# The front of a scan's first block moved into the last blocks of the stage before

## What was changed

Block 0's front leaves `order`. Its pieces are issued inside the steps of the last five shared units: the input products of chunk c in unit LB-4+c, the convolution in two halves, SiLU, the x projection and two rate products in the last unit. The rate steps (Abs, Exp, Ln; grouped by function), two "sp" pieces of VectorE and of GpSimd, the loads of the small weights, of block 0's rows and of the first four spread B rows are issued ahead of the barrier. The output weights load behind it. To have a place, the scan's tiles are laid over memory that the routed units have left (their second weight slot, raw weights and output rows); sizes stay. The last block's closing (SiLU, residual, moments, root, normal, turn, copies, stores) leaves stage 2 and is put among block 0's "f" pieces of the gate in `order`.

```diff
+        front_pe = {**{(LB - 4 + c, 3): [("in", 0, c)] for c in range(4)}, (LB, 5): [("xp", 0, 0)], (LB, 7): [("dt", 0, 0), ("dt", 0, 1)]}
+        front_act = {**{(LB - 4 + c, 4): [("in", 0, c)] for c in range(4)}, **{(LB - 3 + c, 3): [("si1", 0, c)] for c in range(4)}, (LB, 6): [("xp", 0, 0)]}
+        front_dve = {**{(LB - 4 + c, 5): [("cva", 0, c)] for c in range(4)}, **{(LB - 3 + c, 2): [("cvb", 0, c)] for c in range(4)}}
...
+                if u == NU + 2:
+                    sp_front(e, "weights")
...
+                    if k == 0:
+                        sp_front(e, "rows")
+                    if k == NB - 2:
+                        sp_front(e, "spread")
...
+                if n == 15:
+                    pool_front(e)
+            pool_c(e, [("sp", 0, 0), ("sp", 0, 1)])
...
-            silu(NB - 1)
             for c in range(2):
-                closed(NB - 2, c)
-            root(NB - 1)
-            for c in range(2):
-                closed(NB - 1, c)
+                closed(e, NB - 2, c)
+            act_steps(e)
...
-            k = NB - 1
-            weighted(k, 1)
+                dve_c(e, front_dve.get((u, it), ()))
+            weighted(NB - 1, 1)
+            dve_scales(e)
             out(NUN - 1)
-            residual(k)
-            moments2(k)
-            normal(k)
+            dve_rates(e)
+            dve_c(e, [("sp", 0, 0), ("sp", 0, 1)])
...
         def scan_pieces():
-            for c in range(4):
-                yield ("in", 0, c), 2.0
-                yield ("cv", 0, c), 2.8
-            yield ("si", 0, 0), 5.0
-            yield ("xp", 0, 0), 4.0
-            for c in range(2):
-                yield ("dt", 0, c), 1.0
-                yield ("da", 0, c), 1.0
-                yield ("sp", 0, c), 6.0
             for blk in range(NB):
...
+        CLOSE = [(), ("cs",), ("cr",), ("cq",), ("cn",), ("cx", "cc"), (), ()]
+
         def gate_pieces():
             for blk in range(NB):
                 yield ("split", blk, 0), 1.0
...
                     if i:
                         yield ("fh", blk, i - 1), 0.0
+                    for kind in CLOSE[i] if blk == 0 else ():
+                        yield (kind, 0, 0), 0.0
...
+        def act_steps(e):
+
+            for i in range(2):
+                e.wait_ge(*q_dt.at(i, 0))
+                if i == 0:
+                    e.wait_ge(s_split, 4 * NU)
+                e.activation(dt[:, i, :], wk("dt", 0, i)[:], ACT.Abs).then_inc(c_sp.sem, 1)
+            e.wait_ge(s_wc, 16 * 8)
+            e.activation(al1[:], al1[:], ACT.Exp).then_inc(s_al, 1)
+            for i in range(2):
+                e.wait_ge(*c_sp0.at(f"ab{i}"))
+                e.activation(dt[:, i, :], dt[:, i, :], ACT.Exp, scale=-1.0).then_inc(c_sp.sem, 1)
+            for i in range(2):
+                e.wait_ge(*c_sp0.at(f"ex{i}"))
+                e.activation(dt[:, i, :], dt[:, i, :], ACT.Ln, bias=1.0).then_inc(c_sp.sem, 1)
...
+            else:
+                e.wait_ge(s_yo[0], 16 * len(range(0, NU, 2)))
+                e.wait_ge(s_yo[1], 16 * len(range(1, NU, 2)))
+                e.wait_ge(*c_xd.at(0, 0))
+                e.dma_start(bcd[0], xd[0:32, :]).then_inc(s_bcd, 16)
+                e.wait_ge(s_bcd, 16)
+                for n in range(4):
+                    spread_b(e, n)
...
+            for n in range(4):
+                e.dma_start(WH[n][:].bitcast(F32), fhd[n]).then_inc(s_wh[n], 16)
+                if n < 2:
+                    spread_c(n)
+            e.dma_start(ow[:], opT.rearrange("(k p) e -> p k e", p=P)).then_inc(s_wc, 16)
...
+                elif kind == "cr":
+                    residual(e, NB - 1)
+                    moments2(e, NB - 1)
+                elif kind == "cn":
+                    normal(e, NB - 1)
+                    e.wait_ge(s_wc, 16 * 9)
+                    e.tensor_scalar(ow[:], ow[:], 0.5, None, ALU.mult).then_inc(s_neg, 1)
...
+                if kind == "cx":
+                    for c in range(2):
+                        closed_turned(e, NB - 1, c)
```

More of the change, by code:

```diff
@@ L954, in program @@
         WB.append([sbt("W1h1", [P, 2, 1024], FR), sbt("W1l1", [P, 2, 1024], FR), sbt("W2h1", [P, 8, D], FR), sbt("W2l1", [P, 8, D], FR)])
+        free_rows = at[0]
         raw = [sbt(f"raw{i}", [P, 2048]) for i in range(2)]
+        YO = [sbt(f"YO{i}", [P, 4, D]) for i in range(2)]
+        free_end = at[0]
         HF = [sbt(f"HF{i}", [P, 512]) for i in range(2)]
@@ L962, in program @@
         B2U.append(sbt("B2U1", [P, 1, D]))
-        YO = [sbt(f"YO{i}", [P, 4, D]) for i in range(2)]
-        ACC = [sbt(f"ACC{i}", [P, 4, D]) for i in range(3)]
         NG = 12
         GA = [(sbt(f"ya{i}", [P, D]), sbt(f"yb{i}", [P, D])) for i in range(NG)]
-        xr = [(sbt(f"xr{i}", [P, 4, D]), sbt(f"sr{i}", [P, 4, D])) for i in range(2)]
-        xo = [sbt(f"xo{i}", [P, 4, D]) for i in range(2)]
-        xt = [sbt(f"xt{i}", [P, 2, 512]) for i in range(2)]
+        ACC, xr, xo, xt = [None] * 3, [], [], []
+        for i in (0, 2):
+            ACC[i] = sbt(f"ACC{i}", [P, 4, D])
+        for i in range(2):
+            if i:
+                close_at = at[0]
+                ACC[1] = sbt("ACC1", [P, 4, D])
+            xr.append((sbt(f"xr{i}", [P, 4, D]), sbt(f"sr{i}", [P, 4, D])))
+            xo.append(sbt(f"xo{i}", [P, 4, D]))
+            xt.append(sbt(f"xt{i}", [P, 2, 512]))
+        close_end = at[0]
         s_xr, s_yo, s_x2 = [sem(f"s_xr{i}") for i in range(2)], [sem(f"s_yo{i}") for i in range(2)], sem("s_x2")
@@ L994, in program @@
         for q in range(len(steps) + LAG):
-            for key in ([("h", q)] if q < len(steps) else []) + turned_halves(q):
+            for key in ([("h", q)] if q < len(steps) else []) + turned_halves(q) + front_pe.get(divmod(q, 8), []):
                 wuse[key] = len(wuse)
-        for k in (NB - 2, NB - 1):
-            for c in range(2):
-                wuse["x", k, c] = len(wuse)
+        for c in range(2):
+            wuse["x", NB - 2, c] = len(wuse)
         wkeys = list(wuse)
@@ L1003, in wbank, with bank_free, await_bank, xbank @@
             return pb[wuse[key] % 4]
-        def await_bank(e, *key):
-            if wuse[key] < 4:
-                return
+        def bank_free(*key):
             was, k, *c = wkeys[wuse[key] - 4]
             if was == "h":
[L1011 to L1015, removed]
+                return s_hf, k + 1
+            if was == "t":
+                return s_xtl, 2 * k + c[0] + 1
+            if was == "x":
+                return f_xt, 2 * k + c[0] + 1
+            return c_in.at(f"hist{c[0]}", 0) if was == "in" else c_xd.at(0, 0) if was == "xp" else v_sp.at(c[0], 0)
+        def await_bank(e, *key):
+            if wuse[key] >= 4:
+                e.wait_ge(*bank_free(*key))
+        def xbank(k, c):
+            return wk("cx", 0, c) if k == NB - 1 else wbank("x", k, c)
         def obank(u):
@@ L1083, in pool_units, with silu, root, closed @@
                 e.indirect_dma_start(GA[i][1][:], None, yg[:, :], off(sl2, n)).then_inc(s_ga[n // 4 % 3], 16)
+                if n == 15:
+                    pool_front(e)
+            pool_c(e, [("sp", 0, 0), ("sp", 0, 1)])
+        def silu(e, k):
+            e.wait_ge(s_yoc, 2 * (NU + k) + 2)
+            e.activation(ACC[k % 3][:], ACC[k % 3][:], ACT.Silu).then_inc(f_silu, 1)
+        def root(e, k):
+            e.wait_ge(f_var, k + 1)
+            e.activation(rstd[:, 4 * k:4 * k + 4], rstd[:, 4 * k:4 * k + 4], ACT.Sqrt).then_inc(f_std, 1)
+        def closed(e, k, c):
+            e.wait_ge(f_tp, 2 * k + c + 1)
+            if k >= 2:
+                e.wait_ge(s_xnd[k % 2], 16 * (k // 2))
+            e.activation(xt[k % 2][:, c, :], xbank(k, c)[:], ACT.Copy).then_inc(f_xt, 1)
         def act_units(e):
@@ L1121, in act_units, with residual, moments2, normal @@
                 for kind, k, c in turned_halves(q):
-                    rows_high(k, c) if kind == "t" else closed(k, c)
+                    rows_high(k, c) if kind == "t" else closed(e, k, c)
                 k = u - NU - 1
                 if 0 <= k < NB - 1 and it == 2:
-                    silu(k)
+                    silu(e, k)
                 if 0 <= k < NB - 1 and it == 5:
-                    root(k)
-            silu(NB - 1)
+                    root(e, k)
+                act_c(e, front_act.get((u, it), ()))
             for c in range(2):
-                closed(NB - 2, c)
-            root(NB - 1)
-            for c in range(2):
-                closed(NB - 1, c)
+                closed(e, NB - 2, c)
+            act_steps(e)
+        def residual(e, k):
+            A = ACC[k % 3]
+            e.wait_ge(f_silu, k + 1)
+            e.wait_ge(s_xr[k % 2], 32 * (k // 2 + 1))
+            e.tensor_tensor(A[:], A[:], xr[k % 2][1][:], ALU.mult).then_inc(f_mul, 1)
+            e.wait_ge(f_mul, k + 1)
+            e.tensor_tensor(A[:], A[:], xr[k % 2][0][:], ALU.add).then_inc(f_x2, 1)
+        def moments2(e, k):
+            A = ACC[k % 3]
```

(177 more changed lines are left out.)

126 lines of the change are left out of this document (44 added, 82 removed).

## The program it belongs to

```python
# layer 0, the end: shared expert plus two routed ones, then residual and norm
out = silu(xf @ Ws1 + bs1) @ Ws2 + bs2
for e in range(E):
    h = silu(xf @ We1[e] + be1[e]) @ We2[e] + be2[e]
    out = out + w[:, None] * h
x = x + s * silu(out)
xn = layernorm(x)
# layer 1, the scan
xc, z = split(einsum('btd,ed->bte', xn, in_proj_w))
xs = silu(conv4(xc) + conv_b)
x_dbl = einsum('bti,oi->bto', xs, x_proj_w)          # 16 rates, 16 B, 16 C
dt = softplus(einsum('btr,ir->bti', x_dbl[..., :16], dt_proj_w) + dt_proj_b)
a = exp(dt[..., None] * A); u = dt[..., None] * Bv[:, :, None, :] * xs[..., None]
h = scan(a, u)                                        # h = a h + u along t
y = (einsum('btis,bts->bti', h, C) + xs * D_skip) * silu(z)
s = einsum('bti,di->btd', y, out_proj_w)
# the gate beside it, on the same xn
g = silu(w1 xn) * (w2 xn); g = gelu(h1 g); g = gelu(h2 g); g = silu(w3 g)
x = x + s * g
```

## Baseline

| what | before |
|---|---|
| device time, median of 3 | 2926.68 us |
| profiled execution, its own time | 2930.19 us |
| its span | 2928.4 us |
| PE, DVE, ACT, POOL busy | 90%, 71%, 57%, 42% of the span |
| last second-layer product of the shared expert ends | 1287.3 us |
| first of stage 3's loads is issued | 1303.0 us |
| first scan instruction (L1682) starts | 1385.7 us |
| last scan instruction starts | 2906.2 us |
| granted clock, 1300 to 1319 us and 1319 to 1358 us | 0.50 and 0.78 |

### Its profile

How to read it: one execution, slowest core, us unless ns; L and a number is a source line. 1 busy time by engine, 2 the same in 40 slices (tenths; PEclk the granted TensorE clock), 3 DMA queues, 4 the chain that set the end, 5 groups by cost and what they waited for, 6 DMA issues and landing times.

```text
span 2928.4 us, 37939 instructions
## 1 busy us (share of the span) xinstructions
PE 2634.3 (90%) x13202; PEld 1991.0 (68%) x13202; DVE 2090.1 (71%) x2883; ACT 1659.0 (57%) x2779; POOL 1217.1 (42%) x754
## 2 busy tenths in 40 slices
PE   7999989999999997967988989989889899898798
PEld 5998889899999986854545546646556556465465
DVE  6776556566666645654798888887887878878867
ACT  5554444444444445644756667567556755666554
POOL 2225543000000023202656657656466566565565
PEclk9999999999999998988999989989999999899899
DMA  4553333444444443432544535535445444444353
GB/s 145 184 187 123 142 139 107 143 135 146 150 147 136 144 130 110 137 122 86 167 132 148 176 126 181 168 131 172 135 136 184 142 158 160 137 159 147 119 174 121
DMA packets 221852, 423.69 MB, mean 145 GB/s; under 512 B 24641, under 2 KB 105153, under 8 KB 221650
## 3 DMA queue, kind: packets, MB, share of 16 engines
q1 hardware_dynamic: 215506, 404.27, 41.5%
q0 software_dynamic: 6144, 16.79, 1.8%
HBM read 343.91 MB, written 77.07 MB: 144 GB/s over the span
## 4 chain that ended last, share of the span: by engine, by line
PE 29%; DVE 12%; issue 6%; ACT 6%; POOL 1%; POOLq 0%; DVEq 0%; ACTq 0%
PE pb L1832 9%; DVE pb L1682 6%; PE pb L1913 6%; PE pb L1908 5%; DVE xs L1659 2%; PE pb L1861 2%; PE pb L1876 2%; DVE UU L1686 2%; PE pb L1934 1%; PE pb L1890 1%; PE pb L1844 1%; ACT L1774 1%; PE pb L1895 1%; PE pb L1856 1%; DVE tg L1706 1%
## 5 line engine op out<-in xcount | busy, mean ns | idle before, releaser
L1614 POOL TENSOR_TENSOR UU<-dx,BB 128x1024 f32<-128x1024 f32 x256 | 614.5, 2407 | 482.2 <-PE pb L1832 481.9
L1832 PE MATMUL pb<-UU,ident 128*128 128x512 f32 x1024 | 493.8, 613 | 2.3 <-DVE UU L1686 2.3
L1774 ACT ACTIVATE pb<-dt,al 128x512 f32<-128x512 f32 x512 | 347.5, 689 | 122.3 <-DVE UU L1686 114.0
L1207 DVE TENSOR_TENSOR HL<-HF,HH 128x512 fp32r<-128x512 f32 x248 | 171.3, 691 | 310.1 <-ACT HH L1120 292.1
L1686 DVE TENSOR_TENSOR UU<-pb,CC 128x512 f32<-128x512 f32 x512 | 354.0, 691 | 41.1 <-DMA CC<-bcd 5.7
L1116 ACT ACTIVATE HF<-pb,BU 128x512 f32<-128x512 f32 x248 | 170.9, 689 | 350.1 <-PE pb L1277 301.0
L1682 DVE TENSOR_TENSOR_SCAN pb<-pb,hs,UU 128x512 f32<-128x512 f32 x256 | 328.5, 1283 | 51.3 <-ACT pb L1774 41.8
L1682 DVE TENSOR_TENSOR_SCAN pb<-pb,UU 128x512 f32<-128x512 f32 x256 | 313.1, 1223 | 60.6 <-ACT pb L1774 56.6
L1832 PEld LDWEIGHTS pb<-UU,ident 128*128 128x128 f32 x1024 | 196.1, 196 | 223.9 <-issue 188.4
L1908 PE MATMUL pb<-HAh,WH 128*128 128x512 f32 x1024 | 315.7, 447 | 31.8 <-ACT tg L1800 9.6
L1082 POOL DMA_INDIRECT ya<-yg,sl x32 | 32.6, 1018 | 641.7 <-DMA yg<-YO 562.2
(11 more groups left out here) (282 smaller groups left out, 5196.1 us busy)
## 6 DMA issues: line engine op xcount, KB each, us to landing
WH<-fhd SPq DMA_DIRECT2D x176, 512.0 KB, 3.3
BB<-bcd SPq DMA_DIRECT2D x256, 256.0 KB, 4.7
CC<-bcd SPq DMA_DIRECT2D x256, 256.0 KB, 4.8
raw<-in_w1a SPq DMA_DIRECT2D x23, 1024.0 KB, 5.1
raw<-in_w2a SPq DMA_DIRECT2D x23, 1024.0 KB, 7.8
xg<-zt SPq DMA_DIRECT2D x23, 512.0 KB, 5.8
TM<-xg SPq DMA_DIRECT2D x23, 512.0 KB, 8.7
yg<-YO SPq DMA_DIRECT2D x23, 512.0 KB, 3.1
```

What stands on the lines that cost most here:

```text
L1207: e.tensor_tensor(HH[q % 4][1][:], HF[q % 2][:], HH[q % 4][0][:].bitcast(F32), ALU.subtract).then_inc(s_hl, 1)
L1614: e.tensor_tensor(ubuf(n)[:], dx[:, 2 * p:2 * p + 2, :], BB[n % 4][:].rearrange("p (a m) -> p a m", a=1).to_broadcast([P, 2, 512]), ALU.mu ...
L1774: e.activation(abank(n, c)[:], dt[:, 2 * p + c, :], ACT.Exp, scale=al1[:, 2 * p + c, s:s + 1]).then_inc(c_a.sem, 1)
L1832: t = e.matmul(pb[3 + c][:], ident[:], ubuf(n)[:, c, :], start=(s == 0), stop=(s == 15))
```

## Measured

Faster: a run takes 1.7% less time than it did.

The changed kernel takes 2876.03 us (median of 8 runs, 2874.0 to 2880.96) against 2927.25 us before (8 runs); the ratio is 0.9831, 95% interval 0.9816 to 0.9846, so it is 1.7% faster.

The account below looks back on a forecast made before the run. In the 99 us stretch nothing was bound by throughput; among the scan steps TensorE was nearest to a bound. -81 + 16 + 32 + 3 = -30 us gave 2897 us, 8 in 10 between 2868 and 2920 us.

Parts of the forecast that it names:

- The shortened stretch: Between the shared expert's last second-layer product and the first scan: 99 us, 18 us left, first scan 81 us sooner.
- The expert's steps: In the shared expert's steps, TensorE busy 87.5 of 90 us: the front's products lengthen them by about 16 us.
- The gate's displaced work: Among the scan steps: 38.5 us of TensorE's gate chunks from beside the old front now fall there, charged 32 us.
- The closing beside the gate: The last block's closing, put beside the gate, adds some 3 us of waits.
- The other side: Strongest way to a slower kernel, by stalls, gate, closing and barrier: near 2937 us; slower by over 0.5% had chance 0.08.
- stalls in the expert's steps: Part of the other side: in-order engines stall on the inserted pieces, 1 us in each of about 15 expert steps.
- the gate's full price: Part of the other side: the gate's displaced work costs its full 43 us among the scan steps.
- a longer barrier: Part of the other side: the barrier ahead of the scans still waits 10 us longer for the spread rows.
- the closing's hold-up: Part of the other side: the closing holds up the scan, 15 us more.

## Afterwards

### Why the prediction was right, and which terms were mis-sized

The prediction was 2897 us, between 2868 and 2920 us, faster; measured were 2876.03 us against 2927.25 us before, a ratio of 0.9831. The main cause is the stretch from the shared expert's last product to the first scan, 98.4 us before and 18.3 us after. The largest part of it, some 37 us, was not work but the order of work: block 0's front (its input products, convolution, x projection and rates) stood between the gate's first pieces in every engine's fixed order. In the kernel before, with the gate's pieces put behind the front and nothing else changed, the front took 33.4 instead of 70.8 us, and the time fell by a ratio of 0.9885, about two thirds of the whole gain. Moving the early loads and the last block's closing (its SiLU, residual, moments, normalized rows and turn) alone took 17.7 us off the stretch (ratio 0.9941). Hiding the front inside the expert's steps took another 19.9 us off it and made those steps 11.5 us longer: with the front behind the expert's last product, but ahead of the gate, the ratio was 0.9855. Some 5 of the 80 us belong to none of these runs alone.

- **The shortened stretch.** Forecast: 81 us sooner, 18 us left, by taking the closing, the loads and the front out of it. Measured: 80.1 us sooner, 18.3 us left. The front as a chain of pieces going through the engines in order was the right reading; that it was a 33 us chain, tangled with the gate's pieces, the forecast did not say and did not need, since it took the whole front away.
- **The expert's steps.** Forecast: 16 us longer. Measured: 8.4 us in one pair of profiles and 11.4 in the other (766.4 to 774.8, 761.1 to 772.5). The forecast took the input products' duration, 2.6 us a chunk, from a stretch at a granted clock of 0.78. Inside the steps, at 1.00, one takes 1.88 us; all of the front's products come to 4 x 1.88 + 3.63 + 1.98 = 13.1 us, and some of that fills TensorE's idle time: before, it was busy 87.5 of 90 us there, and after the change 117.30 of 117.30 us.
- **The gate's displaced work.** The gate's products that had run beside the old front were to lengthen the scans by 32 us, as if these were nearly bound by TensorE. This term was mis-sized most. In the two kernels that have that work among the scans and the closing elsewhere (the gate put behind the front; the closing back ahead of the barrier), the first block took 183.9 and 185.0 us, 184.7 us before: 8 us more TensorE work (157.5 to 165.4 us in the first of them) took no time, so a busy share of 85% left room for it. About two thirds of the displaced products fell into the later blocks. These took 8 to 12 us more together; how much of that is the gate's is open, since a kernel with the front back among the gate's pieces, and so with before's interleaving, took 8.9 us more there too.
- **The closing beside the gate.** Forecast: 3 us of waits. Measured: with the closing back ahead of the barrier the first block took 185.0 instead of 195.7 to 199.0 us, so it costs 11 to 14 us among the scans, with 1 to 2 us in that from the scaling of the output weights behind it; it saves 10.0 us ahead of them. Moving it brought nothing that can be measured: ratio 0.9825 with it back, 0.9831 with it moved. The forecast looked at waits and left out that the scans run on VectorE, which does most of the closing.
- **The other side** was put at 2937 us, by stalls in the expert's steps, the gate's full price and a longer barrier. That figure does not follow from its terms: with the forecast's 81 and 16 us they come to -81 + 16 + 15 + 43 + 15 + 10 = 18 us above the time before, near 2945 us. Of its parts only the closing's hold-up came, 11 to 14 of the 15 us; the steps grew by less than the products put into them, the gate's price was far below 43 us, and the stretch with the barrier in it is the forecast 18 us.

In the first pair of profiles the expert's steps cost 7.6 us less than forecast, and the scans, with the gate's work and the closing, 22.7 us (14.3 in the first block, 8.4 in the later ones) instead of 35. With 2.5 us from the part ahead of stage 2, which the change does not touch, that is why the forecast lay 21 us above the measured time. The mechanism was right; that the number came no further off is partly luck, since the closing's underestimate offset 8 to 11 us of the gate's overestimate.

What stays open is the cause of the 8 to 12 us in the later blocks. The kernel with the front back among the gate's pieces shows them too: in one block with a lower granted clock (0.94 against 0.96 at equal work, 3.3 us longer), in the next at an equal clock with slower convolution pieces on VectorE (15.1 against 11.9 us, the block 5.8 us longer). So they cannot all be put down to the displaced work.

### What to carry to other kernels

When two streams of work share engines that keep a fixed order, look for circles in the chain of waits: a piece of one stream that waits for a piece of the other on each of two engines. Reordering the list, a change of two lines here, brought two thirds of what moving the work brought. Before moving a chain to "where there is room", price it at the clock of its new place, and price a piece by the engine that it takes from the critical work, not by its waits alone.

### What the runs showed of the hardware

- Four VectorE instructions on 128 x 256 rows took 1.38 us together ahead of the barrier and 4.50 us among the scans, and the scaling of 128 x 1024 elements behind them 2.83 us. GpSimd worked from 1352.00 to 1358.02 us without a gap beside the later of them, as its timeline in the changed kernel shows:

```profile
1352.00 2.40 POOL L1677 TENSOR_TENSOR UU<-dx,BB 128x1024 f32<-128x1024 f32 x1 [1.20 <-PE pb L1933]
1354.35 1.32 POOL L1696 TENSOR_TENSOR HAl<-tg,HAh 128x512 fp32r<-128x512 f32 x1
1355.63 2.39 POOL L1677 TENSOR_TENSOR UU<-dx,BB 128x1024 f32<-128x1024 f32 x1
```

  The Trainium skill, page "SBUF — State Buffer", section "SBUF: two separate sides", says that VectorE in some modes and GpSimd share a pair of ports as an exclusive lock that is held for the whole instruction. The trace agrees: the scaling, which begins at 1355.74 us, ends at 1358.57 us, 0.55 us behind GpSimd's UU product at 1358.02 us. Of the four instructions, the two that ran before 1352.00 us took 0.41 us each, as ahead of the barrier, and the third, from 1351.97 us, took 2.58 us and ended 0.15 us behind GpSimd's first product. With the closing ahead of the barrier the scaling fell between two GpSimd instructions and took 0.68 us.
- The part ahead of stage 2's first product, the same program in every kernel here, took 509.0 to 520.9 us (511.5 and 520.9 us in the two profiles of the kernel before), while the scans from the second block on took 1358.0 us in both profiles of the kernel before.
